# Two cross-attention layers on one core: three of the four per-batch transposes moved from TensorE to DMA, on f16 halves

## The chip, the cores and the metric

The kernel runs on one core of one Trainium2 chip. The metric is the device time of one execution in microseconds (us); lower is better. The engines of the core are TensorE (PE, matmuls; PEld is its weight load), VectorE (DVE), ScalarE (ACT), GpSimd (POOL) and SyncE (SP), which here issues every DMA.

## What is computed

The reference, cut to what matters (B = 32 batches, T = 112 tokens, S = 375 context rows, C = 256 channels, 16 heads in both layers):

```python
# layer 0: head size 16, weights quantised to three levels times their mean size
xn = (x - mean(x)) * rsqrt(var(x) + 1e-5) * ln_gamma + ln_beta
q, k, v = xn @ bq(Wq).T + bq_, ctx @ bq(Wk).T + bk, ctx @ bq(Wv).T + bv
x1 = x + (softmax(q k^T / 4) v) @ bq(Wo).T + bo
# layer 1: head size 64
normed = x1 * rsqrt(mean(x1 * x1) + 1e-6) * norm_w
q, k, v = normed @ wq, ctx @ wk, ctx @ wv
out = x1 + (softmax(q k^T) v) @ wo
```

All inputs and outputs are float32. The kernel keeps that accuracy on f16 matmuls by splitting a float32 value into a high f16 part and a low f16 part (the rest), and adding the products.

## The kernel before

Every engine runs its own hand-written instruction list; semaphores tie them together. The main loop is `body(b, n, m, parity)`, once for each batch n, and it holds three batches at a time: it finishes layer 1 of batch b = n - 1, does layer 0's scores and the projections of layer 1 for batch n, and prepares layer 0 of batch m = n + 1. On PE one body runs in this order: the last value tiles (v1) and layer 0's scores s0(2) to s0(11) with its weighing w0; layer 1's scores s1(0) to s1(11) with its weighing w1, and between them small projections (the keys and values of layer 0 of m, q0 of m, the output projection of layer 0); then, in the second half, row maxima (rows0, rows1), the key, query and value projections of layer 1 (k1, queries1, value_tile1) and the output projection of layer 1 (project_out1), and at the end s0(0) and s0(1) of the next batch.

A matmul contracts over the partitions. Four things have tokens in the partitions and are needed with channels in them: layer 0's normalised x (`xn[0]`), layer 1's normalised x (`xn[1]`), and the two halves of layer 1's attention output (`on1`, 1024 columns). PE turns all of them, in float32, into PSUM (`transpose_x`, L500; `transpose_out`, L649). ACT copies the result to SBUF (`transposed_x`, L924, which applies layer 0's gamma and beta as scale and bias on the way; `output1`, L949), DVE takes the high part (`x_hi`, L1135; `output1_hi`, L1188) and POOL the low part (`x_lo`, L1407; `output1_lo`, L1430). The consumers are `queries0` (L507), `queries1` (L549) and `project_out1` (L667).

PSUM banks are handed out in fixed turns: `bank_turns` (L65) lays the names of `PROJ_TURNS` on the two banks of `proj` and those of `ROW_TURNS` on the two banks of `mps` alternately, and a user of a bank waits until the user before it has been read out. Layer 0's scores go to two banks of `sps`, so s0(u) waits for the exponential of u - 2, which is ACT's `exp` (L941).

SP issues its DMAs in program order, and a wait on SP holds everything behind it. In one body (L402): the row of layer 1's maxima (`rows1`), the next x (`load_x`), the regrouping of layer 0's queries and keys (`gather_row_queries0` to `gather_keys0`), the next context (`load`), the doubling of layer 1's queries (`double_queries1`), the row of layer 0's maxima (`rows0`), the copy of layer 1's keys (`copy_kb1`), the output (`store`).

Of the kernel before, what the change touches and what calls it, by code (L numbers as in the profile page):

```python
# [36 lines left out]
ALU = mybir.AluOpType  # L37
# [5 lines left out]
P = 128  # L43
# [8 lines left out]
LAYER1 = ("V1.3", "V1.4", "mT1", "V1.5", "oT0", "O1")  # L52
AHEAD = ("xT0", "q0", "K0.0", "K0.1", "V0.0", "V0.1")
PROJ_TURNS = (
    ["V1.3", "V1.4", "V1.5"]
    + ["K1.0", "O0", "V0.0", "K1.1", "oT0"]
    + ["V0.1", "K1.2", "q1.0", "q1.1", "K1.3", "V1.0", "K1.4", "V1.1", "K1.5", "K1.6", "O1", "K1.7", "V1.2"]
)
ROW_TURNS = ["mT1", "xT0", "q0", "K0.0", "K0.1", "xT1"]


EARLY = ("xT0", "K0.0", "K0.1", "q0", "V0.0", "V0.1", "K1.0", "K1.1", "K1.2", "K1.3")


def bank_turns(body, last):  # L65

    order = [(name, 0) for name in EARLY if name in body]
# [8 lines left out]
def build(nc, x, ctxT, WqT0, bq, WkT0, bk, WvT0, bv, WoT0, bo, ln_g, ln_b, wq1, wk1, wv1, wo1, norm_w, out):  # L76
# [12 lines left out]
    PROJ_BANKS = bank_turns(PROJ_TURNS, LAST)  # L89
    ROW_BANKS = bank_turns(ROW_TURNS, LAST)  # L90
# [3 lines left out]
    with ExitStack() as ctx:  # L94
# [31 lines left out]
        lnbp = sb("lnbp", [P, KT], F32)  # L126
        nwp = sb("nwp", [P, KT], F32)
# [28 lines left out]
        xTh = [sb(f"xTh{l}", [P, KT, T], F16) for l in range(2)]  # L156
        xTl = [sb(f"xTl{l}", [P, KT, T], F16) for l in range(2)]
# [18 lines left out]
        o32_1 = sb("o32_1", [P, 8, T], F32)  # L176
        oh1 = sb("oh1", [P, 8, T], F16)
        ol1 = sb("ol1", [P, 8, T], F16)
# [25 lines left out]
        out_full = [sem(f"out_full{i}") for i in range(2)]  # L204
        out_read = [sem(f"out_read{i}") for i in range(2)]
# [18 lines left out]
        nw_done = [sem(f"nw_done{l}") for l in range(2)]  # L224
        xn_ready = [sem(f"xn_ready{l}") for l in range(2)]
# [23 lines left out]
        ol1_ready = sem("ol1_ready")  # L249
        out_stored = sem("out_stored")  # L250
# [7 lines left out]
        def place(name, b):  # L258

            if name in ("oT1", "V0.2"):  # L260
                i = name == "V0.2"
                return ops[:, int(i), :], out_full[i], out_read[i], b
            if name in ROW_TURNS:
# [32 lines left out]
        def _(sp):  # L296
# [91 lines left out]

            def rows0(n):
# [12 lines left out]
            def body(b, n, m):  # L402
# [46 lines left out]
            rows0(0)  # L449
            load(1)  # L450
# [9 lines left out]
        def _(pe):  # L460
# [133 lines left out]
            def transpose_max0(b):  # L594
# [3 lines left out]
                if b >= 2:  # L598
                    taken(pe, "oT1", b - 2)
# [67 lines left out]
            def project_out1(half, b):  # L667
# [6 lines left out]
                pe.wait_ge(ol1_ready, b * 2 + half + 1)  # L674
                for k in range(4 * half, 4 * half + 4):
                    w = slice(C * k, C * k + C)
                    for n, (oo, ww) in enumerate(((oh1, wh1), (oh1, wl1), (ol1, wh1))):
                        mm = pe.matmul(proj[0:T, i, 0:C], oo[:, k, :], ww[:, 3, w],  # L678
# [11 lines left out]
            def body(b, n, m, parity):  # L690
# [49 lines left out]
                if m is not None:  # L740
                    transpose_x(0, m)
# [43 lines left out]
                if b is not None:  # L785
                    transpose_out(0, b)
                w1(8)

                if n is None:
                    transpose_out(1, b)  # L790
                    project_out1(0, b)
                    project_out1(1, b)
                else:
# [4 lines left out]
                    k1(2)  # L798
# [728 lines left out]
```

## Time and profile before

| | us |
|---|---|
| median of 3 runs | 1528.75 (1526.59 to 1530.63) |
| the profiled execution | 1529.84 |
| its span, first to last instruction | 1528.0 |
| PE busy in the span | 1487.3 (97%) |
| ACT busy | 1116.9 (73%) |
| DVE busy | 1078.0 (71%) |
| POOL busy | 920.4 (60%) |

The granted clock of TensorE was 0.993 of full speed over the span. Matmuls overlap in the trace, so the interval from the start of one to the start of the next is what one costs, not its own duration. A row of a timeline gives start, duration, engine, line, operation, the tile that is written and those that are read, and, in brackets, idle time of that engine just before and what ended it.

### The profile page before, as it was taken

How to read it: one execution, taken by the hardware profiler on the slowest of the kernel's cores; microseconds unless marked ns; L12 is line 12 of the kernel's file. 1: busy time of each engine (PE TensorE's matmuls, PEld its weight loads, DVE VectorE, ACT ScalarE, POOL GpSimd, SP SyncE). 2: the span in 40 equal slices, each digit the busy share in tenths (PEclk: the TensorE clock that was granted, in tenths of full speed). 3: DMA queues.
4: the chain of work that ended last, by engine and by line, in shares of the span. 5: the costliest groups of instructions: out<-in, count | busy, mean ns of one | idle time of the engine just before them, and what ended most of it. 6: DMA issues, size and time to landing. Idle time of an engine off the chain costs nothing.

```text
span 1528.0 us, 50721 instructions
## 1 busy us (share of the span) xinstructions
PE 1487.3 (97%) x20548; PEld 1060.5 (69%) x20548; DVE 1078.0 (71%) x2787; ACT 1116.9 (73%) x2501; POOL 920.4 (60%) x1036
## 2 busy tenths in 40 slices
PE   4799999999999999999999999999999999999997
PEld 2477667777667777667777667777667777667765
DVE  7676777676777676777676777676777676777653
ACT  4577777777777777777777777777777777777773
POOL 4366656656656665656656656666656656656643
PEclk9899999999999999999999999999999999999999
DMA  6533343333343333343333343332343333343211
GB/s 150 139 69 67 61 80 75 66 72 66 61 80 74 67 72 68 60 80 74 67 72 66 62 80 73 68 72 64 64 80 73 68 72 67 60 81 72 56 33 33
DMA packets 167208, 109.34 MB, mean 72 GB/s; under 512 B 82058, under 2 KB 166146, under 8 KB 166978
## 3 DMA queue, kind: packets, MB, share of 16 engines
q1 hardware_dynamic: 166978, 106.12, 34.0%
q8 instruction: 164, 2.69, 0.8%
q14 instruction: 66, 0.54, 0.1%
HBM read 21.32 MB, written 3.67 MB: 16 GB/s over the span
## 4 chain that ended last, share of the span: by engine, by line
PE 95%; DVE 2%; ACT 1%; issue 1%; DMA 0%; POOL 0%; POOLq 0%; ACTq 0%
PE proj L545 16%; PE proj L531 16%; PE ops L643 12%; PE proj L678 6%; PE sps L617 6%; PE sps L612 6%; PE ops L636 5%; PE proj L557 5%; PE sps L618 5%; PE mps L479 3%; PE mps L573 3%; PE proj L496 2%; PE mps L586 2%; PE sps L586 1%; PE ops L496 1%; PE proj L664 1%
## 5 line engine op out<-in xcount | busy, mean ns | idle before, releaser
L1386 POOL TENSOR_TENSOR KA<-k,KA 64x375 f16<-64x375 f32 x512 | 470.4, 919 | 318.4 <-ACT k L889 290.9
L946 ACT ACTIVATE prob<-sps 128x448 f32<-128x448 f32 (+1 forms) x768 | 396.7, 548 | 71.2 <-PE sps L612 38.4
L888 ACT ACTIVATE KA<-proj 64x375 f16<-64x375 f32 x512 | 244.8, 478 | 150.3 <-PE proj L531 147.2
L1162 DVE TENSOR_REDUCE mx<-mps 112x1 f32<-112x375 f32 x512 | 255.9, 541 | 118.8 <-PE mps L586 65.7
L1162 DVE TENSOR_REDUCE mx<-sps 112x1 f32<-112x375 f32 x448 | 222.7, 539 | 19.8 <-PE sps L586 19.8
L643 PE MATMUL ops<-V,prob 128*64 128x65 f32 (+3 forms) x6144 | 199.8, 221 | 0.0
L643 PEld LDWEIGHTS ops<-V,prob 128*64 128x64 f32 (+3 forms) x6144 | 186.5, 130 | 14.0 <-issue 6.3
L617 PE MATMUL sps<-qA,KA 128*128 128x112 f16 x1536 | 192.8, 214 | 3.5 <-DMA qB<-mT 2.4
L618 PE MATMUL sps<-qB,KB 128*128 128x112 f16 x1536 | 191.8, 214 | 0.0
L617 PEld LDWEIGHTS sps<-qA,KA 128*128 128x128 f16 x1536 | 146.8, 98 | 38.8 <-issue 14.0
L531 PE MATMUL proj<-ctxh,wh 128*128 128x375 f16 x512 | 167.3, 327 | 0.5 <-ACT k L889 0.5
L531 PE MATMUL proj<-ctxl,wh 128*128 128x375 f16 x512 | 166.0, 324 | 0.0
L531 PE MATMUL proj<-ctxh,wl 128*128 128x375 f16 x512 | 165.7, 324 | 0.0
L618 PEld LDWEIGHTS sps<-qB,KB 128*128 128x128 f16 x1536 | 150.9, 98 | 7.9
L545 PE MATMUL proj<-wh,ctxh 128*128 128x512 f16 (+1 forms) x384 | 146.8, 382 | 0.0
L545 PE MATMUL proj<-wl,ctxh 128*128 128x512 f16 (+1 forms) x384 | 145.2, 378 | 0.0
L545 PE MATMUL proj<-wh,ctxl 128*128 128x512 f16 (+1 forms) x384 | 145.2, 378 | 0.0
L1386 POOL TENSOR_TENSOR qB<-q,qh 64x448 f16<-64x448 f32 x128 | 134.1, 1048 | 10.0
L902 ACT ACTIVATE V<-proj 128x512 f32<-128x512 f32 (+1 forms) x192 | 115.9, 604 | 21.9 <-PE proj L545 18.6
L889 ACT ACTIVATE k<-proj 128x375 f32<-128x375 f32 x256 | 123.9, 484 | 2.9
L612 PE MATMUL sps<-q,K 97*128 97x224 f16 x768 | 121.1, 263 | 3.8 <-DMA q<-mT 2.9
L1386 POOL TENSOR_TENSOR xTl<-xT,xTh 128x224 f16<-128x224 f32 x64 | 39.1, 611 | 129.9 <-DVE xTh L1137 127.5
(139 smaller groups left out, 3209.8 us busy)
## 6 DMA issues: line engine op xcount, KB each, us to landing
KB<-KA SPq DMA_DIRECT2D x64, 384.0 KB, 5.6
qA<-qh SPq DMA_DIRECT2D x128, 112.0 KB, 2.5
K<-kh SPq DMA_DIRECT2D x64, 192.0 KB, 5.1
ctx<-in_ctxT SPq DMA_DIRECT2D x32, 375.0 KB, 5.8
q<-qh SPq DMA_DIRECT2D x64, 112.0 KB, 3.0
KR<-kh SPq DMA_DIRECT2D x128, 48.0 KB, 2.0
K<-kl SPq DMA_DIRECT2D x32, 192.0 KB, 5.0
x<-in_x SPq DMA_DIRECT2D x32, 112.0 KB, 2.2
```

The source lines that it names most:

```text
L531: mm = pe.matmul(proj[:, i, 0:S], w, c, start=k == 0 and n == 0, stop=k == KT - 1 and n == 2)
L545: mm = pe.matmul(proj[0:rows, i, :], c, w, start=k == 0 and n == 0, stop=k == KT - 1 and n == 2)
L612: mm = pe.matmul(sps[:, u % 2, 2 * T * i:2 * T * i + 2 * T], K0[0:97, 2 * g + i, keys], q0[0:97, 2 * g + i, :, :], start=True, stop=True)
L617: pe.matmul(o, KA[:, h, keys], qA[:, h, :], start=True, stop=False)
L618: mm = pe.matmul(o, KB[:, h, keys], qB[:, h, :], start=False, stop=True)
L643: mm = pe.matmul(ops[t:t + n, g % 2, (D1 + 1) * i:(D1 + 1) * (i + 1)], p[:, T * i + t:T * i + t + n], V1[0:rows, c, h, :], start=c == 0 an ...
L888: nc.scalar.activation(KA[r, 2 * t + half, 0:S], bank[r, 0:S], ACT.Copy)
L889: nc.scalar.activation(slot, bank[:, 0:S], ACT.Identity, scale=scale, bias=bias).then_inc(free, 1)
L902: nc.scalar.activation(V1[0:rows, u // 2, at:at + 8, 0:D1], bank[0:rows, :].rearrange("p (h d) -> p h d", d=D1), ACT.Copy).then_inc(free, 1)
L946: nc.scalar.activation(prob[0:rows, u % NPROB, :], sps[0:rows, u % 2, 0:G], ACT.Exp, scale=SCALE1 if layer else SCALE0).then_inc(exp_done[ ...
L1162: nc.vector.tensor_reduce(mx[layer][0:T, at:at + 1], bank, AX.X, ALU.max).then_inc(max_done[layer], 1)
L1386: nc.gpsimd.tensor_tensor(out, a, hi, ALU.subtract).then_inc(done, 1)
```

## The change

The second output transpose, the first, and the one of layer 0's x (from batch 1 on) leave PE. The split into high and low f16 parts is now done with the tokens still in the partitions: `output1_hi` and `output1_lo` work on `on1` itself, into `on1s` (112 x 2 x 4 x 128 for each half), and `x0`'s parts go into `xn0s` (112 x 2 x 256). SP then issues one transposing DMA for each: `turn_x0` (112 x 512 f16, 112 KB) into `xT0s`, and `turn_output1` for each half (112 x 1024 f16, 224 KB) into `oT1s`. PE's `queries0` and `project_out1` wait for these DMAs.

Gamma and beta of layer 0 now lie along the free dimension, so they are loaded spread over the partitions (`lngb`, `lnbb`), and DVE applies them: `centre_x0` computes (x - mean) * gamma right after the statistics, `normalise_x0` computes that times the root plus beta after the root, and then copies the high part. ACT's evacuations `output1` and layer 0's `transposed_x` go. Batch 0's x keeps the path through PE.

Some things change places: on PE `value_tile0(2, m)` stands ahead of `queries1(0, n)`; on ACT `transposed_x(1, n)` stands ahead of `key_tile(1, 1)`; on POOL `x0_lo` stands between the two halves of `queries1_lo`, and `output1_lo(0)` and `x_lo(1)` ahead of `key_tile1(1)`; on SP `turn_x0` stands ahead of `gather_row_queries0`, and the two output transposes around `load`. The bank turns lose the names xT0 and oT0.

```diff
-LAYER1 = ("V1.3", "V1.4", "mT1", "V1.5", "oT0", "O1")
-AHEAD = ("xT0", "q0", "K0.0", "K0.1", "V0.0", "V0.1")
+LAYER1 = ("V1.3", "V1.4", "mT1", "V1.5", "O1")
+AHEAD = ("q0", "K0.0", "K0.1", "V0.0", "V0.1")
...
-ROW_TURNS = ["mT1", "xT0", "q0", "K0.0", "K0.1", "xT1"]
+ROW_TURNS = ["mT1", "q0", "K0.0", "K0.1", "xT1"]
...
+            def turn_output1(half, b):
+
+                sp.wait_ge(ol1_ready, b * 2 + half + 1)
+                sp.dma_start_transpose(oT1s[:, half].rearrange("p a k t -> p (a k) t"),
+                                       on1s[0:T, half].rearrange("t a k d -> t (a k d)")).then_inc(oT1_in[half], 16)
+
+            def turn_x0(n):
+
+                sp.wait_ge(xTl_ready[0], n + 1)
+                sp.dma_start_transpose(xT0s[:].rearrange("p a k t -> p (a k) t"),
+                                       xn0s[0:T].rearrange("t a c -> t (a c)")).then_inc(xT0_in, 16)
...
                 if m is not None:
+                    turn_x0(m)
                     gather_row_queries0(m)
                     gather_row_keys0(m)
                     gather_queries0(m)
                     gather_keys0(m)
+                if b is not None:
+                    turn_output1(0, b)
                 if m is not None and m < LAST:
                     load(m + 1)
+                if b is not None:
+                    turn_output1(1, b)
...
             rows0(0)
+            for tile, v in ((lngb, ln_g), (lnbb, ln_b)):
+                sp.dma_start(tile[0:T, :], bass.AP(tensor=v.tensor, offset=0, ap=[[0, T], [1, C]])).then_inc(ln_in, 16)
             load(1)
...
             def queries0(b):
                 bank, full = take("q0", b)
-                pe.wait_ge(xTl_ready[0], b + 1)
+                if b == 0:
+                    pe.wait_ge(xTl_ready[0], 1)
+                else:
+                    pe.wait_ge(xT0_in, b * 16)
...
-            def transpose_out(half, b):
-
-                bank, full = take(f"oT{half}", b)
-                pe.wait_ge(o_done[1], b * 4 + 2 * half + 2)
-                for i in range(4):
-                    at = P * (4 * half + i)
-                    mm = pe.transpose(bank[:, T * i:T * i + T], on1[0:T, at:at + P], ident[0:T, 0:T])
-                mm.then_inc(full, 1)
...
-                pe.wait_ge(ol1_ready, b * 2 + half + 1)
+                pe.wait_ge(oT1_in[half], b * 16 + 16)
+                oh, ol = oT1s[:, half, 0], oT1s[:, half, 1]
...
                 v1(5, 0)
-                if m is not None:
-                    transpose_x(0, m)
                 s0(8)
...
                     transpose_x(1, n)
-                if b is not None:
-                    transpose_out(0, b)
                 w1(8)
...
                     k1(2)
+                    if m is not None:
+                        value_tile0(2, m, 1 - parity)
                     if b is None:
                         pe.wait_ge(w1_lo, 2)
                     queries1(0, n)
                     rows0(1, m)
-                    if m is not None:
-                        value_tile0(2, m, 1 - parity)
-                    if b is not None:
-                        transpose_out(1, b)
                     queries1(1, n)
...
+            def centre_x0(nb, parity):
+
+                x, gain = (v.rearrange("t (k p) -> t k p", k=KT) for v in (x32[0:T, parity, :], xn[0][0:T, :]))
+                if nb == 1:
+                    dve.wait_ge(ln_in, 32)
+                nc.vector.scalar_tensor_tensor(out=gain, in0=x, scalar=mv[0][0:T, 0:1],
+                                               in1=lngb[0:T, :].rearrange("t (p k) -> t k p", k=KT),
+                                               op0=ALU.subtract, op1=ALU.mult).then_inc(xc0_done, 1)
+
+            def normalise_x0(nb):
+
+                root(0, nb)
+                dve.wait_ge(xc0_done, nb)
+                y = xn[0][0:T, :].rearrange("t (k p) -> t k p", k=KT)
+                nc.vector.scalar_tensor_tensor(out=y, in0=y, scalar=small[0][0:T, 6:7],
+                                               in1=lnbb[0:T, :].rearrange("t (p k) -> t k p", k=KT),
+                                               op0=ALU.mult, op1=ALU.add).then_inc(xn_ready[0], 1)
+                dve.wait_ge(xn_ready[0], nb + 1)
+                nc.vector.tensor_copy(xn0s[0:T, 0, :], xn[0][0:T, :]).then_inc(xTh_ready[0], 1)
...
             def output1_hi(half, b):
-                taken(dve, f"oT{half}", b)
-                at = slice(4 * half, 4 * half + 4)
-                nc.vector.tensor_copy(oh1[:, at, :], o32_1[:, at, :]).then_inc(oh1_ready, 1)
+                dve.wait_ge(o_done[1], b * 4 + 2 * half + 2)
+                nc.vector.tensor_copy(on1s[0:T, half, 0].rearrange("t k d -> t (k d)"),
+                                      on1[0:T, 8 * D1 * half:8 * D1 * half + 8 * D1]).then_inc(oh1_ready, 1)
...
                 if b is not None:
                     queries1_lo(0, b)
+                if m is not None:
+                    x0_lo(m)
+                if b is not None:
                     queries1_lo(1, b)
...
+                if b is not None:
+                    output1_lo(0, b)
+                if n is not None:
+                    x_lo(1, n)
                     if b is not None:
                         key_tile1(1, n)
-                    x_lo(1, n)
-                if b is not None:
-                    output1_lo(0, b)
+                if b is not None:
+                    output1_lo(1, b)
```

## Rows read from the trace of the kernel before

**Rows 1.** The page: its first line, and the chain that ended last by engine.

```profile
span 1528.0 us, 50721 instructions
...
PE 95%; DVE 2%; ACT 1%; issue 1%; DMA 0%; POOL 0%; POOLq 0%; ACTq 0%
```

**Rows 2.** The list of starts of line L600 (count, ns min/median/max, first and last start).

```profile
L600 PE MATMUL ops<-ident,mx x32: 259/261/264, 33.1 to 1448.8; 112*16 112x112 f32 x32
```

**Rows 3.** Timeline of PE, the output transposes of one body and what follows each.

```profile
745.13 0.55 PE L655 MATMUL proj<-ident,on 112*128 112x112 f32 x4
...
745.61 2.08 PE L643 MATMUL ops<-V,prob 119*64 119x65 f32 x64
...
751.39 0.55 PE L655 MATMUL ops<-ident,on 112*128 112x112 f32 x4
...
751.78 0.21 PE L557 MATMUL proj<-xTh,wh 128*128 128x112 f16 x1
```

**Rows 4.** Timeline of ACT, PE and PEld around the transposes of layer 0's x.

```profile
727.59 0.52 ACT L946 ACTIVATE prob<-sps 128x448 f32<-128x448 f32 x1
...
727.69 0.36 PE L504 MATMUL mps<-ident,xn 112*128 112x112 f32 x2
...
727.89 0.64 PE L612 MATMUL sps<-q,K 97*128 97x224 f16 x4
...
728.16 0.11 PEld L612 LDWEIGHTS sps<-q,K 97*128 97x128 f16 x2 [0.17 <-ACT prob L946]
...
729.15 0.79 ACT L928 ACTIVATE xT<-mps,lnbp,lngp 128x112 f32<-128x112 f32 x2
```

**Rows 5.** Timeline of DVE, layer 0's statistics, root and normalisation.

```profile
722.37 0.15 DVE L1114 TENSOR_SCALAR small<-mv 112x1 f32<-112x1 f32 x1
...
725.26 0.21 DVE L1126 TENSOR_SCALAR small<-small 112x1 f32<-112x1 f32 x1
...
725.52 0.72 DVE L1131 TENSOR_SCALAR xn<-x,mv,small 112x256 f32<-112x256 f32 x1
```

**Rows 6.** Timeline of POOL: queries of layer 1, low parts of x and output.

```profile
723.94 4.36 POOL L1386 TENSOR_TENSOR qB<-q,qh 64x448 f16<-64x448 f32 x4
...
732.20 0.61 POOL L1386 TENSOR_TENSOR xTl<-xT,xTh 128x224 f16<-128x224 f32 x1 [3.90 <-DVE xTh L1137]
...
754.30 1.03 POOL L1386 TENSOR_TENSOR ol<-o,oh 128x448 f16<-128x448 f32 x1
```

**Rows 7.** Timeline of PE: the places where the moved data are consumed.

```profile
730.51 0.21 PE L617 MATMUL sps<-qA,KA 128*128 128x112 f16 x1
...
733.57 0.21 PE L512 MATMUL mps<-xTh,wt 128*128 128x112 f16 x1
...
761.03 0.32 PE L678 MATMUL proj<-wh,oh 128*112 128x256 f16 x1
...
762.93 0.32 PE L678 MATMUL proj<-wh,oh 128*112 128x256 f16 x1
```

**Rows 8.** Timeline of SP's queue: issues beside which the new DMAs stand.

```profile
728.32 0.58 SPq L387 DMA_DIRECT2D x<-in_x  x1
...
748.19 0.60 SPq L381 DMA_DIRECT2D ctx<-in_ctxT  x1
```

**Rows 9.** DMA issues by tile: count, KB each, median us from issue to landing.

```profile
qA<-qh SPq DMA_DIRECT2D x128, 112.0 KB, 2.5
...
K<-kl SPq DMA_DIRECT2D x32, 192.0 KB, 5.0
...
QR<-qh SPq DMA_DIRECT2D x128, 28.0 KB, 1.9
```

**Rows 10.** Timelines of PE (first body) and DVE (last body).

```profile
46.12 0.21 PE L512 MATMUL mps<-xTh,wt 128*128 128x112 f16 x1 [1.13 <-POOL xTl L1386]
...
1520.37 0.42 DVE L1183 TENSOR_TENSOR on<-ops,rcp 112x256 f32<-112x256 f32 x1
...
1525.30 0.42 DVE L1256 SCALAR_TENSOR_TENSOR xout<-proj,x 112x256 f32<-112x256 f32 x1 [2.78 <-PE proj L678]
```

More of the change, by code:

```diff
@@ L48, with bank_turns @@
 RMS_EPS = 1e-6
-LAYER1 = ("V1.3", "V1.4", "mT1", "V1.5", "oT0", "O1")
-AHEAD = ("xT0", "q0", "K0.0", "K0.1", "V0.0", "V0.1")
+LAYER1 = ("V1.3", "V1.4", "mT1", "V1.5", "O1")
+AHEAD = ("q0", "K0.0", "K0.1", "V0.0", "V0.1")
 PROJ_TURNS = (
     ["V1.3", "V1.4", "V1.5"]
-    + ["K1.0", "O0", "V0.0", "K1.1", "oT0"]
+    + ["K1.0", "O0", "V0.0", "K1.1"]
     + ["V0.1", "K1.2", "q1.0", "q1.1", "K1.3", "V1.0", "K1.4", "V1.1", "K1.5", "K1.6", "O1", "K1.7", "V1.2"]
 )
-ROW_TURNS = ["mT1", "xT0", "q0", "K0.0", "K0.1", "xT1"]
-EARLY = ("xT0", "K0.0", "K0.1", "q0", "V0.0", "V0.1", "K1.0", "K1.1", "K1.2", "K1.3")
-def bank_turns(body, last):
-    order = [(name, 0) for name in EARLY if name in body]
+ROW_TURNS = ["mT1", "q0", "K0.0", "K0.1", "xT1"]
+PROJ_EARLY = ("V0.0", "V0.1", "K1.0", "K1.1", "K1.2", "K1.3")
+ROW_EARLY = ("xT0", "K0.0", "K0.1", "q0")
+def bank_turns(body, last, early):
+    order = [(name, 0) for name in early]
     for n in range(last + 2):
@@ L155, in build @@
         xT32 = [sb(f"xT32_{l}", [P, KT, T], F32) for l in range(2)]
-        xTh = [sb(f"xTh{l}", [P, KT, T], F16) for l in range(2)]
-        xTl = [sb(f"xTl{l}", [P, KT, T], F16) for l in range(2)]
+        xn0s = sb("xn0s", [P, 2, C], F16)
+        xT0s = sb("xT0s", [P, 2, KT, T], F16)
+        xTh = [xT0s[:, 0], sb("xTh1", [P, KT, T], F16)]
+        xTl = [xT0s[:, 1], sb("xTl1", [P, KT, T], F16)]
         q32 = sb("q32", [P, 2, 4, T], F32)
@@ L203, in build @@
         row_read = [sem(f"row_read{i}") for i in range(2)]
-        out_full = [sem(f"out_full{i}") for i in range(2)]
-        out_read = [sem(f"out_read{i}") for i in range(2)]
+        out_full = sem("out_full")
+        out_read = sem("out_read")
         ctx_in = sem("ctx_in")
@@ L249, in build @@
         ol1_ready = sem("ol1_ready")
+        oT1_in = [sem(f"oT1_in{i}") for i in range(2)]
         out_stored = sem("out_stored")
@@ L947, in exp @@
                                      scale=SCALE1 if layer else SCALE0).then_inc(exp_done[layer], 1)
-            def output1(half, b):
-                bank, free = full(f"oT{half}", b)
-                nc.scalar.activation(o32_1[:, 4 * half:4 * half + 4, :],
-                                     bank[:, 0:G].rearrange("p (k t) -> p k t", t=T), ACT.Copy).then_inc(free, 1)
             def output0(i, n):
@@ L986, in body @@
                         row_max1(b)
-                    if u == 9 and m is not None:
-                        transposed_x(0, m)
                     if u == 9 and b is None:
@@ L1115, in statistics, with root @@
                                         ).then_inc(ve_done[layer], 1)
-            def normalise_x(layer, nb, parity=0):
+            def root(layer, nb):
                 s, n = small[layer], nw_done[layer]
@@ L1127, in normalise_x @@
                 dve.wait_ge(n, nb * 3 + 3)
+            def normalise_x(layer, nb, parity=0):
+                root(layer, nb)
+                s = small[layer]
                 if layer:
@@ L1293, in body @@
                     queries0_hi(m)
-                elif m is not None:
-                    x_hi(0, m)
                 if n is not None:
@@ L1319, in body @@
                 if b is not None:
-                    normalise1(2, b)
+                    output1_hi(0, b)
                 if n is not None:
@@ L1323, in body @@
                 if b is not None:
+                    normalise1(2, b)
                     normalise1(3, b)
@@ L1335, in body @@
                     queries1_hi(0, n)
-                    if b is not None:
-                        output1_hi(1, b)
                     maxima(0, range(8, 12), m)
@@ L1431, in output1_lo @@
                 pool.wait_ge(oh1_ready, b * 2 + half + 1)
-                at = slice(4 * half, 4 * half + 4)
-                lo_part(ol1[:, at, :], o32_1[:, at, :], oh1[:, at, :], ol1_ready, b * 2 + half + 1)
+                hi, lo = (on1s[0:T, half, i].rearrange("t k d -> t (k d)") for i in range(2))
+                lo_part(lo, on1[0:T, 8 * D1 * half:8 * D1 * half + 8 * D1], hi, ol1_ready, b * 2 + half + 1)
             def body(b, n, m, parity):
```

56 lines of the change are left out of this document (24 added, 32 removed).

## The prediction

> **What bounds the kernel.** I read the page first. Its chain of work that ended last is TensorE (PE) for 95% of 1528.0 us [rows 1], so work of another engine counts only where PE waits for it. Next I read how the 32 batches repeat: the transpose of layer 0's row maxima (L600) starts once per batch, and from the second start (73.9, in the list of its starts) to the last of [rows 2] lie 30 equal bodies of 45.83 us. I then read one body, 715 to 761 us, engine by engine. Its second half (745 to 767) is a dense row of matmuls with no idle between them, and ScalarE (ACT) evacuates each tile with idle before it; its first half (721 to 745) alternates scores with exponentials, and there PE and ACT run nearly level. The reader should see in [rows 3] that an output transpose sits directly between two matmul groups, and in [rows 4] that the transpose of layer 0's x is followed by a PE wait for ACT.
>
> **What PE loses.** Per batch, eight four-byte transposes of layer 1's output and two of layer 0's normalised x.
>
> Second output half: its four start at 751.39, the next group at 751.78 [rows 3]: 0.39 us. First half: 745.13 to 745.61 [rows 3], 0.48 us; the step into the four-byte group L643 stays behind, so I count the same 0.39 and keep 0.48 as the upper bound. Both stand where PE never waits, so the gain is whole: 0.78 us a body.
>
> Layer 0's x: 727.69 to the scores at 727.89, 0.20 us on paper. But the second of those scores, the tenth of layer 0, writes the bank that exponential 7 reads. That runs on ACT at 727.59 for 0.52, and PE's weight load at 728.16 shows 0.17 idle for it [rows 4]. Nothing ahead of that exponential changes, so without the transposes PE reaches the wait earlier and stands there: gain 0. In its favour: ACT also loses the two evacuations at 729.15, 0.79 us [rows 4], which relieves the following exponentials. Bounds 0 and 0.20; I take 0.10, as the row shows the wait at its place but ACT is loaded lightly after it.
>
> V0.2 moved ahead of the q1 halves changes no PE work. It waits for the last normalise1, which today is complete before the place it moves to; cost 0; its cover is the key tile k1(2), which stands ahead of it, and without that it would wait for at most one VectorE (DVE) operation, 0.42 us [rows 10], a body.
>
> **What other engines gain.** DVE: layer 0's 0.72 us normalisation [rows 5] and its copy to f16 become two scalar_tensor_tensor operations and a copy. Neither new form occurs with both inputs in SBUF; the nearest row is the residual's, 112x256, 0.42 us [rows 10]. Bounds 0.42 and 0.72 each; I take 0.45 and 0.35 for the copy. DVE idles after this until layer 0's output is ready, so the work itself is free; what matters is when x is ready (below). GpSimd (POOL) subtracts 256 columns where it had 224 at 0.61 us [rows 6]: 0.70; its two output halves grow from 448 to 512 columns, 1.03 to 1.18 us. ACT loses four instructions a batch and gains none. The other moves (V0.1, transposed_x(1) ahead of K1.1's evacuation, x_lo(1) ahead of key_tile1(1), fewer bank turns) start layer 1's x no later than today: cost 0, with PE's k1(2) and V0.2 as cover; without that cover POOL's output half, 1.18 us a body, would be the price.
>
> **The new chain of layer 0's x.** Statistics end at 722.52 [rows 5]; centring takes 0.45 and delays the row maxima and the root behind it by at most that. The root today ends at 725.47 [rows 5], so then 725.92; scaling 726.37; copy 726.72. POOL has finished the first half of the queries (two of the four operations from 723.94, 4.36 us in all: at 726.1 [rows 6]), takes the low part of x to 727.45, and does the other query half (2.18 us) until 729.65. Layer 1's first score at 730.51 [rows 7] waits for that half: 0.86 us of margin. The sync engine's queue (SP) is past load_x (728.32 and 0.58) at 728.90 [rows 8] and issues the transpose there. The q0 matmuls start at 733.57 [rows 7]. So the transpose has **4.6 us**.
>
> **The price of a DMA transpose** is in no row. The layer 0 one moves 112 KB in one instruction. Lower bound: a plain SBUF-to-SBUF copy of 112 KB, 2.5 us to landing [rows 9]. Upper bound: its four 128-column blocks, 28 KB each, one after the other at the 1.9 us that a 28 KB copy takes [rows 9]: 7.6 us. I take 2.5, since size and issue are those of the 112 KB row; then it lands at 731.4, 2.2 us early, and costs nothing. The Trainium skill agrees with the lower end: its page Advanced Engine Details and Errata, section X-Bar Transpose (TRN2), says that such DMAs are as fast as regular ones; no run here shows it, and by it the sum stays.
>
> The output halves, 224 KB each, land 3 to 5 us after issue by the 112 KB and 192 KB rows [rows 9], 15.2 us by eight blocks in turn. The first is issued behind the key gathers, where load stands today (748.19 [rows 8]), and is needed at 761.03 less the 0.8 us gained [rows 7]: 12 us. The second is needed at 762.93 less 0.8; even if its low part ended as late as today (755.33 [rows 6]) it has 6.8 us. Behind it on SP wait the four doublings of layer 1's queries, the row maxima's row and the key copies; a hold of some microseconds on the queue changes none of them, as the doubled queries are first read in the next body's layer 1 scores (730.51 [rows 7] and a body of 45.83 later: 776.3). Taken: 0.
>
> **Once only.** In the first body q0 already waits for x (1.13 us [rows 10]); now the transpose stands behind two broadcast loads of gamma and beta and the four weight copies on SP: 0 to 5 us later, I take 2.5. In the last body no work covers the chain from the last normalisation (1520.37) to the residual (1525.30 [rows 10]): a DMA of at least 2.5 us replaces a PE transpose of 0.39 and an evacuation: 1.5 us (bounds 1 and 5).
>
> **Sum.** 31 bodies x (0.78 + 0.10) = 27.3 off, 4.0 on: -23.3. The profiled execution took 1529.84 around its span of 1528.0, 1.09 above the median of the runs; on the median, 1528.75 - 23.3 = **1505.5 us**.
>
> **Rivals.**
> (A) The transpose of x lands late. PE takes its work in order, so every microsecond beyond 733.57 is paid 31 times. The gain is used up when it is late by 23.3 / 31 = 0.75 us, that is at 5.35 us from issue. At the upper bound, 7.6 us, it is 3.0 late: -23.3 + 93 = 1598 us, and the outputs would come late on top. For it: no transpose has been timed here, and the crossbar may well work block by block. Against: it is one instruction of a plain copy's bytes, and SP issues nothing else between load_x and the gathers of the next queries.
> (B) It lands barely late, 4.9 to 5.6 us, like the 192 KB copy's 5.0 [rows 9]: 0.3 to 1.0 us late, -14 to +8, near **1525**. The Trainium skill (VectorE: DVE Perf Modes, The three transpose paths) gives 1309 ns for a 128x128 block by the crossbar; four in turn are an estimated 5.2 us, 0.6 late, which would leave 1524. Against it: blocks of one instruction need not pay their start each.
> (C) POOL's order. The low part of x now stands ahead of the second query half, and POOL waits for DVE. If both new DVE operations take 0.72 and the copy 0.6, that half ends at 730.4, and each 0.1 us beyond 730.45 costs 3.1 us: up to 0.5 us late, 1521. Against: the margin is 0.86 us by the nearer rows.
> (D) The output transposes are absorbed like those of x, ACT being the real bound: then -0 to -8, 1521 to 1533. Against: in the second half ACT's idle before each tile ends with PE.
>
> **How the numbers follow.** Forecast 0.66, with its own range 1497 (0.39 + 0.48 + 0.20 in 31 bodies, 1.5 on) to 1517 (x worth nothing, once-only 7, 0.2 us of small waits a body). C 0.06, B 0.08, D 0.02, A 0.18. Leaving out A and the slow end of B gives 1497 to 1531. About 0.3% (4.6 us) is what a measurement here can tell from no change. Faster: forecast, C and a third of B, 0.75; same: the middle of B, and D, 0.06; slower: A and the rest, 0.19.
>
> **What would show it.** Right: bodies of about 44.95 us between the L600 transposes; no idle on PE ahead of q0's matmuls; PE's idle ahead of the tenth score of layer 0 grown from 0.17 to 0.3 or more; both output halves landed before the projection. Wrong: idle on PE ahead of q0 ended by the transpose (A, B); idle ahead of layer 1's first score ended by POOL's query half (C); new idle before the tiles of the second half (D). The prediction falls with a transposing DMA of more than 4.6 us.

## The result and the profile after

The changed kernel takes **1506.61 us** (median of 4 runs, 1506.27 to 1507.20) against 1528.92 of the kernel before in the same call: a ratio of 0.9854, 95% interval 0.9842 to 0.9866, or 22 us off. The forecast was 1505.5. The profiled execution took 1506.27, its span 1504.5, 23.5 less than before's 1528.0 [rows 1]. The granted clock was 0.986 over the span and 0.993 before; nearly all of the lower level lies ahead of the second body, and the bodies behind it ran at 1.00 in both. First the page of the changed kernel: its first line, and the chain that ended last, by engine.

```profile
span 1504.5 us, 49993 instructions
...
PE 91%; DVE 3%; ACT 3%; issue 2%; DMA 1%; POOL 1%; SPq 0%; ACTq 0%; POOLq 0%
```

TensorE still sets the time, but ScalarE and VectorE stand in the chain for more than before (95, 1 and 2% there). The transpose of layer 0's row maxima, once per batch [rows 2], has this row now (count, ns min/median/max, first and last start):

```profile
L627 PE MATMUL ops<-ident,mx x32: 261/261/265, 32.4 to 1426.5; 112*16 112x112 f32 x32
```

Its starts split the saved time (each number is rounded by itself). The distance from the fourth to the thirty-first is 45.87 us a body before and 45.01 after: **0.86 us a body**. The prediction's 45.83, and so its 44.95, take in the second body, which is a shorter one (44.8).

| stretch | before | after | difference |
|---|---|---|---|
| up to the first start | 33.1 | 32.4 | -0.7 |
| first body | 40.8 | 43.4 | +2.6 |
| second body | 44.8 | 45.4 | +0.6 |
| the 29 bodies after it | 1330.1 | 1305.3 | -24.9 |
| from the last start to the end | 79.2 | 78.0 | -1.2 |

**The output transposes.** The timeline of PE at the two places where they stood, ahead of it the row of before that comes just ahead of the first of [rows 3]:

```profile
744.94 0.36 PE L504 MATMUL mps<-ident,xn 112*128 112x112 f32 x2
```

```profile
736.26 0.36 PE L530 MATMUL mps<-ident,xn 112*128 112x112 f32 x2
736.54 2.08 PE L670 MATMUL ops<-V,prob 119*64 119x65 f32 x64
...
741.98 0.36 PE L602 MATMUL mps<-KR,QR 32*112 32x375 f16 x2
...
742.28 0.22 PE L586 MATMUL proj<-xTh,wh 128*128 128x112 f16 x1
```

The four-byte weighing (L670) now follows the transpose of layer 1's x by 0.28. Before, that transpose took 0.19 and the output's four 0.48 [rows 3], 0.67 together: 0.39 gone. At the second place, where the four stood for 0.39 [rows 3], the query projection now follows the matmuls of layer 0's row maxima (L602) directly. Nothing waits in either.

**Layer 0's x.** The timelines of PE, PEld and ACT around the place of its transposes [rows 4]:

```profile
719.07 0.83 PE L639 MATMUL sps<-q,K 97*128 97x224 f16 x4
```

```profile
719.53 0.11 PEld L639 LDWEIGHTS sps<-q,K 97*128 97x128 f16 x2 [0.36 <-ACT prob L958]
```

```profile
718.96 1.52 ACT L958 ACTIVATE prob<-sps 128x448 f32<-128x448 f32 x3
```

The tenth score's weight load waits 0.36 for exponential 7 (exponentials are counted from 0, so the tenth score, s0(9), is the one that waits for it), the first of the three in ACT's row. Before, it waited 0.17 [rows 4]: of the 0.20 that left TensorE, 0.19 became wait at this spot.

**The new chain of x.** DVE, POOL, SP's queue and PE (layer 1's first score, then q0), with the landing of the DMA, min/median/max:

```profile
713.81 0.90 DVE L1144 SCALAR_TENSOR_TENSOR xn<-x,mv,lngb 112x256 f32<-112x256 f32 x1
...
717.13 0.67 DVE L1153 SCALAR_TENSOR_TENSOR xn<-xn,small,lnbb 112x256 f32<-112x256 f32 x1
717.84 0.29 DVE L1157 CAST xn0s<-xn 112x256 f16<-112x256 f32 x1
```

```profile
712.55 1.88 POOL L1405 TENSOR_TENSOR KA<-k,KA 64x375 f16<-64x375 f32 x2 [2.33 <-ACT k L901]
...
715.37 2.15 POOL L1405 TENSOR_TENSOR qB<-q,qh 64x448 f16<-64x448 f32 x2
718.27 0.67 POOL L1405 TENSOR_TENSOR xn0s<-xn,xn0s 112x256 f16<-112x256 f32 x1 [0.76 <-DVE xn0s L1157]
...
719.02 2.14 POOL L1405 TENSOR_TENSOR qB<-q,qh 64x448 f16<-64x448 f32 x2
```

```profile
720.33 1.24 SPq L405 DMA_TRANSPOSE xT0s<-xn0s  x1
...
721.83 0.21 PE L644 MATMUL sps<-qA,KA 128*128 128x112 f16 x1
...
724.89 0.56 PE L541 MATMUL mps<-xT0s,wt 128*128 128x112 f16 x8
```

```profile
L405 SPq DMA_TRANSPOSE xT0s<-xn0s x31: 1220/1226/2497, 45.9 to 1394.8; - x31
...
DMA to landing us min/median/max: 2.4/2.6/4.1
```

The transpose is issued at 720.33; with the median landing of 2.6 us it is there at 722.9, and q0 wants it at 724.89. Those 2 us of spare time are why the rivals A and B did not come: the price stood at the lower bound taken from the 112 KB copy [rows 9]. The spare time is not the same in every body: seven of the 31 landings took 3.3 to 4.1 us (the section on layer 1's x shows what goes with them), and the least that was left, the first body apart, was 0.8 us. The page VectorE: DVE Perf Modes of the Trainium skill (section The three transpose paths) has 1309 ns for a 128x128 block; four such blocks, an estimated 5.2 us in turn, do not add up in this row.

The output's DMAs (issued at 739.30 and 742.80) have this landing:

```profile
L399 SPq DMA_TRANSPOSE oT1s<-on1s x64: 1222/1352/3044, 109.0 to 1497.3; - x64
...
DMA to landing us min/median/max: 2.9/4.8/7.7
```

**Once only.** The first and the last body's waits, on DVE and PE:

```profile
38.90 0.48 DVE L1144 SCALAR_TENSOR_TENSOR xn<-x,mv,lngb 112x256 f32<-112x256 f32 x1 [3.13 <-DMA lnbb<-in_ln_b]
...
1501.75 0.42 DVE L1280 SCALAR_TENSOR_TENSOR xout<-proj,x 112x256 f32<-112x256 f32 x1 [5.82 <-PE proj L697]
```

```profile
49.10 0.91 PE L541 MATMUL mps<-xT0s,wt 128*128 128x112 f16 x8 [3.57 <-DMA xT0s<-xn0s]
...
1496.50 0.29 PE L697 MATMUL proj<-wh,oT1s 128*112 128x256 f16 x1 [1.72 <-DMA oT1s<-on1s]
...
1500.19 0.32 PE L697 MATMUL proj<-wh,oT1s 128*112 128x256 f16 x1 [2.21 <-DMA oT1s<-on1s]
```

q0 of the first body comes 3.0 us later than before (46.12 [rows 10]): VectorE had to wait for beta, and the transpose then stood behind the weight copies. Its wait grew from 1.13 to 3.57, by 2.4 of the 2.6 that this body lost. The granted clock of the body was lower too, 0.65 for 0.79, and what that costs in it was not separated. In the second body PE waits once for GpSimd's second query half, ahead of layer 1's first score; before and with x on TensorE (e1) this wait is absent. The wait (us, times, longest) and GpSimd's low part of x ahead of it:

```profile
PE sps L644 <- POOL qB L1405: 1.3, 1, 1.3
```

```profile
86.54 2.58 POOL L1405 TENSOR_TENSOR xn0s<-xn,xn0s 112x256 f16<-112x256 f32 x1 [1.51 <-DVE xn0s L1157]
```

The low part took 2.58 for the 0.67 of other bodies; VectorE works beside it on a weight, once, from 86.31 for 2.29. It is the wait of rival C, in one body, and goes with the 0.6 of the table. At the end the way from the last normalisation (start 1495.05) to the residual (1501.75) takes 6.7 us, where it took 4.9 [rows 10]. The last stretch is 1.2 shorter all the same: it also lost its output transposes, and the granted clock over its last 28 us was 0.94 before and 1.00 after.

### The profile page after: what moved, and what is told of

Same layout as the page of the kernel before. It is cut to its first block, busy times and chain, and to the rows that moved or that the text cites. A ratio compares the mean times of both kernels' runs of the same rounds, so it can differ in the third digit from the quotient of the medians.

```text
span 1504.5 us, 49993 instructions
## 1 busy us (share of the span) xinstructions
PE 1457.6 (97%) x20230; PEld 1029.2 (68%) x20230; DVE 1082.9 (72%) x2818; ACT 1066.0 (71%) x2375; POOL 929.3 (62%) x1036
## 4 chain that ended last, share of the span: by engine, by line
PE 91%; DVE 3%; ACT 3%; issue 2%; DMA 1%; POOL 1%; SPq 0%; ACTq 0%; POOLq 0%
PE proj L560 16%; PE proj L574 15%; PE ops L670 13%; PE proj L697 6%; PE sps L644 6%; PE ops L663 5%; PE proj L586 5%; PE sps L645 5%; PE sps L639 5%; PE mps L505 3%; PE mps L602 3%; PE proj L522 2%; PE mps L615 2%; PE sps L615 1%; DVE mx L1186 1%
## 5 line engine op out<-in xcount | busy, mean ns | idle before, releaser
L670 PE MATMUL ops<-V,prob 128*64 128x65 f32 (+3 forms) x6144 | 199.7, 221 | 0.0
L670 PEld LDWEIGHTS ops<-V,prob 128*64 128x64 f32 (+3 forms) x6144 | 186.4, 130 | 13.8 <-issue 6.3
L1405 POOL TENSOR_TENSOR on1s<-on,on1s 112x512 f16<-112x512 f32 x64 | 74.2, 1160 | 122.1 <-DVE on1s L1214 122.1
L639 PE MATMUL sps<-q,K 97*128 97x224 f16 x768 | 124.2, 264 | 7.3 <-DMA q<-mT 2.8
L914 ACT ACTIVATE V<-proj 128x512 f32<-128x512 f32 (+1 forms) x192 | 115.1, 599 | 22.3 <-PE proj L574 19.0
```

The costliest lines, as they stand in the source:

```text
L639: mm = pe.matmul(sps[:, u % 2, 2 * T * i:2 * T * i + 2 * T], K0[0:97, 2 * g + i, keys], q0[0:97, 2 * g + i, :, :], start=True, stop=True)
L670: mm = pe.matmul(ops[t:t + n, g % 2, (D1 + 1) * i:(D1 + 1) * (i + 1)], p[:, T * i + t:T * i + t + n], V1[0:rows, c, h, :], start=c == 0 an ...
L914: nc.scalar.activation(V1[0:rows, u // 2, at:at + 8, 0:D1], bank[0:rows, :].rearrange("p (h d) -> p h d", d=D1), ACT.Copy).then_inc(free, 1)
L1405: nc.gpsimd.tensor_tensor(out, a, hi, ALU.subtract).then_inc(done, 1)
```

## The experiments

Each is an edit of the changed kernel; ratios are to the kernel before, run in the same call. "Body" is the mean distance from the fourth to the thirty-first transpose of layer 0's maxima.

| label | what is different | us | ratio, 95% interval | body |
|---|---|---|---|---|
| | the changed kernel | 1506.61 | 0.9854, 0.9842 to 0.9866 | 45.01 |
| e1_x_on_pe | x back on TensorE | 1504.29 | 0.9835, 0.9822 to 0.9849 | 45.06 |
| e2_exp_first | ScalarE's order | 1499.10 | 0.9803, 0.9790 to 0.9817 | 44.73 |
| e3_x_on_pe_exp_first | both | 1504.24 | 0.9834, 0.9820 to 0.9847 | 45.06 |
| e4_x_late | x's DMA held back | 1569.48 | 1.0258, 1.0244 to 1.0272 | 47.06 |
| e5_first_body | e2, first body's queue | 1495.92 | 0.9778, 0.9764 to 0.9793 | 44.74 |
| e6_x1_dma | e5, layer 1's x by DMA | 1504.20 | 0.9829, 0.9815 to 0.9844 | 44.97 |
| e7_pool_waits | x's low part first on POOL | 1563.10 | 1.0213, 1.0198 to 1.0228 | 46.76 |
| e8_four_dmas | x in four DMAs | 1593.66 | 1.0427, 1.0408 to 1.0445 | 47.79 |
| e9_keys_behind | e6, key gathers later | 1501.82 | 0.9816, 0.9802 to 0.9829 | 44.97 |
| e10_x1_first | e6, x ahead of query gathers | 1496.29 | 0.9781, 0.9768 to 0.9795 | 44.76 |

### x back on TensorE (e1_x_on_pe)

```diff
                 v1(5, 0)
+                if m is not None:
+                    transpose_x(0, m)
...
-                    turn_x0(m)
...
+                    if u == 9 and m is not None:
+                        transposed_x(0, m)
...
-                    centre_x0(m, 1 - parity)
...
-                    normalise_x0(m)
+                    normalise_x(0, m, 1 - parity)
```

> Half of the change undone: layer 0's x goes back to two TensorE transposes and ScalarE's evacuation, as before; layer 1's output stays with the transposing DMA. Theory (TensorE stood still for ScalarE's exponentials where x's transposes stood, so taking them away gave next to nothing): a body 0.05 us longer than after's 45.01, the first body 2.6 us shorter, for it no longer waits for gamma, beta and a transposing DMA: about 1505.5 us (1503 to 1508), no slower than after's 1506.6. Rival (the 0.20 us of the transposes counted in every body, as the upper bound of the prediction had it): 31 x 0.20 - 2.6 = +3.6, about 1510 us.

Measured 1504.29, a body of 45.06. So the outputs alone give more than the whole change, and x's part by itself costs some 2 us: it saves 0.05 us a body and pays more than that in the first two bodies, which are 3.0 and 1.4 us longer in the changed kernel (the first of them at a granted clock of 0.65, for 0.79 in e1). It also gives the outputs' worth by itself: 45.87 - 45.06 = 0.81 a body, of which the two places above explain 0.78; the other 0.03 stays open.

### ScalarE's order (e2_exp_first, e3_x_on_pe_exp_first)

```diff
                     if u == 6 and b is not None:
-                        values1(4, b)
                         row_max1(b)
+                    if u == 7 and b is not None:
+                        values1(4, b)
```

> The changed kernel, with ScalarE's evacuation of V1.4 moved from ahead of the seventh exponential of layer 0 to behind it. Theory (the wait of 0.36 us ahead of the tenth score of layer 0 is ScalarE's order): the wait goes and the body loses 0.2 to 0.36 us, 31 times: about 1495 to 1500 us. Rival (ScalarE is level with TensorE over this whole stretch, so a wait taken away at one score comes back at a later one): within 2 us of 1506.6.

> Both edits together: x on TensorE as before, and V1.4's evacuation behind the seventh exponential. If the order of ScalarE was what swallowed x's transposes, they now cost their 0.20 us a body: 31 x 0.20 = 6.2 above the kernel that has only the order changed, less the 2.6 us of the first body: +3.6 us against it. Rival (ScalarE is level over the stretch): no slower than that kernel, and 2 to 3 us faster for the first body.

(The "seventh" exponential of the expectations is exponential 7, counted from 0.) With x by DMA the edit gives 7.5 us (0.28 a body): the theory's case. The waits of the weight loads of layer 0's scores (total us, times, longest), in the changed kernel and in e2, show 31 waits gone:

```profile
PEld sps L639 <- ACT prob L958: 23.2, 68, 0.7
```

```profile
PEld sps L639 <- ACT prob L958: 12.0, 37, 0.7
```

With x on TensorE it gives nothing. Between e3 and e2 lie 5.1 us, 0.32 us a body, more than the 0.20 that the transposes take. The timelines of ACT and PEld say why, first of e2:

```profile
717.06 0.99 ACT L958 ACTIVATE prob<-sps 119x448 f32<-119x448 f32 x2
718.38 0.98 ACT L958 ACTIVATE prob<-sps 128x448 f32<-128x448 f32 x2 [0.34 <-PE sps L639]
...
719.04 0.10 PEld L644 LDWEIGHTS sps<-qA,KA 128*128 128x128 f16 x1 [0.32 <-issue]
```

and of e3:

```profile
716.18 0.98 ACT L954 ACTIVATE prob<-sps 119x448 f32<-119x448 f32 x2
717.04 0.78 ACT L936 ACTIVATE xT<-mps,lnbp,lngp 128x112 f32<-128x112 f32 x2
717.70 0.99 ACT L954 ACTIVATE prob<-sps 128x448 f32<-128x448 f32 x2
...
718.38 0.10 PEld L638 LDWEIGHTS sps<-qA,KA 128*128 128x128 f16 x1 [0.45 <-issue]
```

In each the first row holds exponentials 8 and 9, the last row of ACT 10 and 11, and the row of PEld is layer 1's first score. In e2 ScalarE idles 0.34 before 10, waiting for TensorE. In e3 it has no idle: x's two evacuations fill that place, so exponential 10 starts 0.54 after the end of 9. Layer 1's first score takes over the bank of exponential 10; its weight load idles 0.45 in e3 and 0.32 in e2. The profile names no releaser there, but the program has it wait for that exponential. The 0.13 between the two and the 0.20 of the transposes make up the 0.32 between the kernels. x's transposes thus cost on two engines that run level here. Taking them off both is worth 0.32 us a body, but only when the older wait for ScalarE ahead of the tenth score goes as well; while that stays, 0.05.

### x late on purpose (e4_x_late)

```diff
                 sp.wait_ge(xTl_ready[0], n + 1)
+                if n >= 2:
+                    sp.wait_ge(ctx_hi, n + 1)
                 sp.dma_start_transpose(xT0s[:]...
```

> The changed kernel, with the transposing DMA of x held back on SyncE's queue until the high part of the context's new rows is written, some 4 us later in each body, so that x lands about 2 us after the place of q0. Theory (TensorE takes its work in order, and the transpose has about 2 us to spare in after): some 2.0 us a body in 30 bodies, +60, about 1567 us (1540 to 1590). Rival (other work covers a late x, the transpose never mattered): under +15 us.

Measured 1569.48, bodies 2.05 longer on average. The waits of PE in e4 (total us, times, longest):

```profile
PE mps L543 <- DMA xT0s<-xn0s: 57.6, 31, 3.4
```

Without the 3.4 of the first body that is 1.8 us a body. The transpose was in time before, and nothing covers it when it is not: to within 0.2 us, the slope of rival A is what the prediction said, one microsecond of lateness for one of body.

### The first body (e5_first_body)

```diff
             load_x(1)
+            for tile, v in ((lngb, ln_g), (lnbb, ln_b)):
+                sp.dma_start(tile[0:T, :], ...).then_inc(ln_in, 16)
             rows0(0)
...
                     load_x(m + 1)
+                if m is not None:
+                    turn_x0(m)
                 if b is None:
                     sp.wait_ge(w0_ok, 4)
```

> The kernel with V1.4's evacuation behind the seventh exponential (1499.1 us), and in the first body alone two moves on SyncE's queue: the loads of gamma and beta go ahead of the row maxima's row, and x's transposing DMA goes ahead of the four weight copies. Theory (the first body's 2.5 us of the prediction are the 3.1 us that VectorE waited for beta, plus the queue): x's q0 matmuls no longer wait 3.4 us for the transpose, about 3.0 us off, once: about 1496 us (1495 to 1497). Rival (the next wait of that body, 3.5 us of TensorE for GpSimd's half of layer 0's output, takes it up): within 1 us of 1499.1.

Measured 1495.92 against 1499.10. The same bodies as e2, 1.2 us less up to the first start and 2.1 from there to the second. The 1.2 are hardly the edit's: e6, e9 and e10 have the same order and start at 32.7 to 32.8, where e2 has 32.7. For the 2.1, the PE row of q0 in e5 has less than half of the wait that it had (3.57 in the changed kernel, 3.4 in e2):

```profile
46.50 0.91 PE L542 MATMUL mps<-xT0s,wt 128*128 128x112 f16 x8 [1.57 <-DMA xT0s<-xn0s]
```

So 1.8 of x's wait in the first body was the queue's order, a mishap of place and not of the transpose; the granted clock of that body also differs a little (0.65 in e2, 0.71 here). This is the fastest kernel of the study, 34 us under the one before.

### Layer 1's x by DMA too (e6_x1_dma, e9_keys_behind, e10_x1_first)

```diff
+            def turn_x1(n):
+                sp.wait_ge(xTl_ready[1], n + 1)
+                sp.dma_start_transpose(xT1s[:]..., xn1s[0:T]...).then_inc(xT1_in, 16)
...
                     gather_queries0(m)
+                if n is not None:
+                    turn_x1(n)
+                if m is not None:
                     gather_keys0(m)
...
-                if n is not None:
-                    transpose_x(1, n)
```

> The kernel of the row above, with layer 1's x treated like layer 0's: the norm's weight applied on VectorE along the free dimension, split there and on GpSimd, transposed by one 112 KB DMA issued ahead of the key gathers; two TensorE transposes, two evacuations and a bank turn go. Theory (a TensorE transpose is worth its time where ScalarE has idle behind it, as at this place): up to 0.29 us a body, the split ends some 1.1 us after the normalisation (734.1 on the scale of the body at 704), the DMA lands 2.6 us after its issue at about 736.8, and q1 needs it at 737.7: -6 to -9 us, about 1488. Rival (it lands late, because the queue is held by the query gathers until 733.7 and the keys behind it): each 0.1 us late costs 3.1 us, so with 0.5 us 1503 or more.

Measured 1504.20: worse than e5 by 8. Where x lands in time the bodies take 44.52 to 44.55 us, 0.20 less than e5's; but in 17 of the 32 q1's weight load waits for it, up to 1.6 us. The place q1 in e6 has these rows, the first of them the idle time of PE and PEld together, in us and times:

```profile
  DMA xT1s<-xn1s: 24.2, 28
...
DMA to landing us min/median/max: 2.4/2.8/4.9
```

Two orders of SyncE's queue followed, first the three key gathers moved from behind x's transpose to behind that of the output (e9), then, from e6 again, x's transpose ahead of the query gathers (e10):

```diff
# e9_keys_behind
                     turn_output1(0, b)
+                if m is not None:
+                    gather_keys0(m)
# e10_x1_first, from e6
+                    turn_x1(n)
+                if m is not None:
                     gather_queries0(m)
                     gather_keys0(m)
```

> The kernel with all of x by DMA (1504.2 us), whose bodies take 44.54 us where layer 1's x landed in time and up to 46.1 where it did not; its three key gathers of 192 KB each, which were issued right behind the transposing DMA, now go behind the first transposing DMA of the output. Theory (the 192 KB copies behind it on the queues stretch the transposing DMA from 2.4 us to as much as 4.9): every body comes to about 44.54, 0.43 less than the mean of 44.97, 30 times: about 1491 us (1489 to 1494), faster than with layer 1's x on TensorE (1495.9). Rival (the query gathers ahead of it, 336 KB on the way when it is issued, stretch it, or the split on VectorE and GpSimd is simply too late): within 3 us of 1504.

> The kernel with all of x by DMA, with layer 1's transposing DMA ahead of the three query gathers (112 KB each), and so ahead of the key gathers too: the queue holds for it until the split is done. Moving the key gathers alone behind it changed nothing that could be told (1501.8 against 1504.2 us; landing 3.4 us median against 2.8). Theory (the query gathers on the way stretch it): landing close to the 2.4 to 2.6 us of layer 0's x, q1 waits for nothing, bodies of 44.54 us: about 1491 us. Rival (something else stretches it, or SyncE's queue is held and the keys come late for the next scores): 1500 us or more.

The key gathers were not the cause: 1501.82, the same mean body. With the query gathers behind it too, x is issued 0.03 us behind the end of its split in every body (up to 0.8 in e6), lands in 2.4 us at the median, and the waits at q1 fall to this:

```profile
  DMA xT1s<-xn1s: 14.7, 17
...
DMA to landing us min/median/max: 2.4/2.4/4.4
```

Body 44.76 and 1496.29 us: between the theory (1491) and its rival (1500), level with e5. Nine weight loads still wait, by up to 1.1 us, and the first body's q1 waits 5.0 us; there x landed in 2.4 us too, so its split ended late. The bodies in which the landing is late differ from the others in one thing. The page counts a DMA queue that it calls "instruction" (q8), with packets of 16 KB. The DMAs of e10 from issue to landing of x, in a late body and in one that is in time, show it:

```profile
q8 instruction: 1, 0.02, 2.4%
...
xT1s<-xn1s SPq DMA_TRANSPOSE x1, 4.2
```

```profile
q1 hardware_dynamic: 480, 0.11, 24.5%
...
xT1s<-xn1s SPq DMA_TRANSPOSE x1, 2.4
```

In 14 of the 32 bodies such a packet starts 0.3 to 1.8 us behind the issue, and these are the ones that land late, in 2.75 to 4.36 us; the other 18 land in 2.38 to 2.42. The same split holds in e6 (15 with a packet: 3.45 to 4.87; 17 without: 2.40 to 2.83), in e9 (17: 3.31 to 4.46; 15: 2.40 to 2.85) and for the seven late landings of layer 0's x in the changed kernel. So the copies ahead on the queue account for landings of up to 2.85 us and for a later issue, and the rest goes with these packets. No run moved them, so this is read from the traces and not tested. Without a packet e10's bodies are the theory's 44.54 (0.22 under the mean: an estimated 6 us in 29 bodies). At this place 3.4 us lie between the issue and q1 (1180.10 and 1183.47 in one body), 1 us more than a landing without a packet; at layer 0's place it is 2 us more, and nothing waits behind the first body.

### GpSimd waits for x (e7_pool_waits)

```diff
+                if m is not None:
+                    x0_lo(m)
                 if b is not None:
                     queries1_lo(0, b)
-                if m is not None:
-                    x0_lo(m)
```

> The changed kernel, with GpSimd's low part of layer 0's x put ahead of both halves of layer 1's queries, so that GpSimd stands idle while VectorE centres and scales x (the rival C of the prediction pushed past its margin). Theory (VectorE's centring of 0.90 and scaling of 0.67 us were long because GpSimd worked at the same time, as they took 0.48 and 0.49 in the first body with GpSimd idle): both fall to about 0.5, the copy ends 0.6 us earlier, the four query operations end about 0.8 us after layer 1's first score wants them: +0.8 in 30 bodies, about 1531 us. Rival (their length has nothing to do with GpSimd): 0.90 and 0.67 stay, the queries are 1.4 us late, about 1549 us.

Measured 1563.10, outside both. The row of the scaling in e7 (its engine's op, count, ns min/median/max), and what PE waited for:

```profile
L1153 DVE SCALAR_TENSOR_TENSOR xn<-xn,small,lnbb x31: 483/485/486, 42.5 to 1446.7; 112x256 f32<-112x256 f32 x31
```

```profile
PE sps L644 <- POOL qB L1405: 51.2, 30, 3.6
```

The scaling fell from 0.67 to 0.485 in every body, as the theory had it. The centring stayed at 0.90 at the median: GpSimd still works on the keys' low parts at that moment. So the copy ended only 0.2 us earlier. The rest of the miss is a handoff: the last query operation ends at 751.29, layer 1's first score starts at 751.74 (0.45 later; 0.36 in the body before). The time lost is 1.75 us a body, and PE's wait explains 1.7 of it.

### Four DMAs for one (e8_four_dmas)

```diff
-                sp.dma_start_transpose(xT0s[:]..., xn0s[0:T]...).then_inc(xT0_in, 16)
+                for a in range(2):
+                    for k in range(KT):
+                        sp.dma_start_transpose(xT0s[:, a, k, :], xn0s[0:T, a, P * k:P * k + P]).then_inc(xT0_in, 16)
```

> The changed kernel, with layer 0's x transposed by four DMAs of one 112x128 block (28 KB) each instead of one of 112 KB. Theory (blocks go side by side over the queues, and the hold of SyncE's queue goes with the bytes): each holds the queue for 0.3 to 0.6 us, the last lands before q0's place, 4.6 us after the first issue, and the time stays at 1505 to 1508 us. Rival (each transposing DMA has a fixed hold of about the 1.24 us that the one of 112 KB showed): the last is issued 3.7 us after the first and lands 1 us or more late in each body, 1535 us or more.

Measured 1593.66: the rival, and more. The rows of the four in e8 (count, ns of SyncE's queue held min/median/max; landing), and the wait:

```profile
L407 SPq DMA_TRANSPOSE xT0s<-xn0s x124: 1130/1232/2613, 46.1 to 1483.3; - x124
...
DMA to landing us min/median/max: 2.3/2.4/4.5
```

```profile
PE mps L542 <- DMA xT0s<-xn0s: 72.7, 31, 6.7
```

A block of 28 KB holds the queue 1.23 us and lands in 2.4 us; the 112 KB in one instruction held it 1.226 and landed in 2.6. So the price on the queue goes by the instruction here, not by the bytes. Four of them hold the queue 5.0 to 6.4 us in a body (762.01 to 768.03 in one). Of the 2.78 us that a body is longer, PE's wait is 2.2 (the first body's 6.7 left out); the granted clock also fell in six of the bodies, to 0.93 to 0.97, and these take 49.0 to 50.8 us.

## Why the prediction was right, and where it was not

- **What bounds the kernel, and the outputs' 0.78 us a body**: borne out. 0.39 is read off at each place, and e1 gives 0.81 with everything else but x. Rival D (absorbed, like x) is out.
- **x's pair, taken at 0.10 a body between 0 and 0.20**: this term was mis-sized. It is 0.05 (after against e1), so nearly all of it was absorbed by the wait for exponential 7, whose idle grew from 0.17 to 0.36 as forecast. The argument for the upper half, that ScalarE's 0.79 us of evacuations would help the exponentials behind, is right as a mechanism (e3 against e2: 0.32 a body, 0.13 of it at layer 1's first score) but could not show while the tenth score waited for an exponential ahead of them.
- **V0.2 moved, other moves**: no cost was seen in the bodies; no run has them alone, and at most the 0.03 left over is theirs.
- **The chain of x**: the two DVE operations were taken at 0.45 each and took 0.90 and 0.67, past 0.72, the upper bound, for the first. The prediction looked at shapes and not at what GpSimd did meanwhile. It cost nothing: the maxima and the root behind the centring lost 0.25 and not 0.45 (the root ends 3.20 us after the statistics, before 2.95 [rows 5]), and the copy ended 4.24 us after the statistics where the prediction had 4.20.
- **Margin at layer 1's first score, 0.86**: 0.67 in the rows (721.16 to 721.83), and e7 shows 0.36 to 0.45 of handoff inside it. Rival C was nearer than it was given, some 0.2 to 0.3 us off, and in the second body its wait came, 1.3 us, once.
- **The DMA's price, 2.5 of bounds 2.5 to 7.6**: 2.6 at the median, 4.1 at most. Landed before q0 with mostly 2 us to spare, and e4 shows that the condition was real: later by 2 us past that place, 63 us lost. Rivals A and B fall on this row. What the upper bound assumed, blocks in turn, happens when they are separate instructions (e8).
- **The outputs' DMAs at 3 to 5 us**: 2.9 to 7.7, median 4.8, beyond the 5 of the prediction but hidden: PE waits for them in the last body alone.
- **Once only, 4.0 (2.5 and 1.5)**: the first body 2.6 and the second 0.6, the last chain 1.8. e5 took most of x's wait in the first body away by order alone.
- **The sum**: 31 x 0.86 = 26.7 off instead of 27.3, so with 23.5 less in the span 3.2 on instead of 4.0. Both terms missed by less than a microsecond, in opposite directions, and that the total comes so near is partly luck. The first two bodies make 4.9 of extra time (2.6 and 0.6 longer, and without the 0.86 that each was to save); the stretches up to the first start and behind the last, 0.7 and 1.2 shorter, take 1.9 off again, where the prediction had nothing for the start and 1.5 more for the end. By the medians 22.3 came off where 23.3 was forecast.

## What to carry to other kernels

Work taken off the bounding engine pays only where that engine does not wait right behind it: read which wait comes next, and mend that too, or the time stays where it was (0.05 us became 0.32 when one evacuation moved). A transposing DMA is worth it for a tile with enough time between the issue and the first use, in one instruction for all its blocks, with no large copies just ahead of it on the queue. Plan with the slow landings and not with the median: the 4.4 us or more of layer 0's place were enough in every body but the first (which had 3.2), the 3.4 of layer 1's were not, though the median landing was 2.4 to 2.6. An experiment that undoes one part of a change can beat the change: here one of the three transposes was not worth moving until its neighbour in ScalarE's list was moved.

## What the runs showed of the hardware

- **A VectorE operation with two inputs in SBUF ends about 0.28 us after the GpSimd work that runs beside it.** In the rows above the centring ends at 713.81 + 0.90 = 714.71 and GpSimd's key work at 712.55 + 1.88 = 714.43; the scaling ends at 717.80 and GpSimd's queries at 717.52. The 0.28 is the same in every body of the changed kernel in which the two meet. With GpSimd idle the same operations take 0.48 to 0.49, in the first body and, for the scaling, in all of e7. The Trainium skill states this in SBUF — State Buffer, section Who interferes with whom: a VectorE instruction with two SBUF inputs contends with a GpSimd instruction that reads SBUF, and the one that comes later blocks. The trace agrees: the GpSimd operation had begun first each time.
- **A transposing DMA holds SyncE's queue 1.23 us whether it moves 28 or 112 KB** and 1.35 for 224 KB; the plain loads of [rows 8] held it 0.58 to 0.60, though the output's store held it 1.83. Landing is 2.4 us for 28 KB, 2.6 for 112 KB, 4.8 for 224 KB among other copies.
- **As fast as a regular DMA** (the Trainium skill, Advanced Engine Details and Errata, section X-Bar Transpose (TRN2)) holds here for the landing of one large instruction, 2.6 us beside the 2.5 of a 112 KB copy [rows 9], and not for the queue's time.
- **A 16 KB packet of the "instruction" queue goes with a late transposing DMA.** In the 14 bodies of e10 in which one starts 0.3 to 1.8 us behind the issue, the landing took 2.75 to 4.36 us; in the other 18 it took 2.38 to 2.42.
